# Patch projection ahead of the mixing blocks, in the score banks, with earlier folds

## What was changed

The patch projection of the next group (`tokens`) moves from behind the second mixing block to ahead of the first, and its two banks come from the score ring instead of proj. On ScalarE the fold is cut in two halves and moves from behind the turned probabilities to the copies of v (in the body one half ahead of v0 and one ahead of v1, in the first part both behind v3); the copy of h1 to h2 and the copy of tok0 move ahead of o00. On VectorE the tok1 copy, its statistics and moments move ahead of o01 and pT11, the output sum h2 of the first half behind `normed("a")`, and qk7 is copied before the row sums of strips 0 and 1. On TensorE the first transposes of z go ahead of the second output projection. The carried waits (two tiny matmuls each) ahead of the first scores block and of the second mixing block are gone; their semaphore waits stand before the last matmul of the block ahead (values 1, output projection 0). `keep_busy` writes to a mix bank.

```diff
--- before.py
+++ after.py
@@ -305,12 +305,13 @@
             ("qk0", "c", 1), ("qk1", "c", 1), ("qk2", "c", 1), ("qk3", "c", 1), ("qk4", "c", 1), ("fqk0", "f", 1),
             ("fqk1", "f", 1), ("qk5", "c", 1), ("fv0", "f", 1), ("fv1", "f", 1), ("qk6", "c", 1), ("qk7", "c", 1),
             ("v0", "c", 1), ("v1", "c", 1), ("v2", "c", 1), ("v3", "c", 1), ("wo0", "f", 1), ("wo1", "f", 1), ("out0", "c", 1),
-            ("tok0", "n", 1), ("tok1", "n", 1), ("out1", "c", 1)],
+            ("out1", "c", 1)],
             last=[("fqk0", "f", 1), ("fqk1", "f", 1), ("fv0", "f", 1), ("fv1", "f", 1), ("u00", "m", 1), ("u01", "m", 1),
                   ("u10", "m", 1), ("u11", "m", 1), ("u20", "m", 1), ("u21", "m", 1), ("wo0", "f", 1), ("wo1", "f", 1)]
             + [(f"u{n}{half}", "m", 1) for n in range(3, SLOT_TILES) for half in range(2)])
         score = Ring(nc, ctx, "score", [("fs0", "f", 1), ("fs1", "f", 1),
-                                        ("s0", "c", 1), ("s1", "c", 1), ("s2", "c", 1), ("s3", "c", 1)],
+                                        ("s0", "c", 1), ("s1", "c", 1), ("s2", "c", 1), ("s3", "c", 1),
+                                        ("tok0", "n", 1), ("tok1", "n", 1)],
                      last=[("ranksA", "m", 1), ("tableA", "m", 1), ("fs0", "f", 1), ("fs1", "f", 1), ("d0", "m", 1),
                            ("d1", "m", 1), ("d2", "m", 1), ("d3", "m", 1), ("ranksB", "m", 1), ("d4", "m", 1),
                            ("d5", "m", 1), ("tableB", "m", 1)] + [(f"d{n}", "m", 1) for n in range(6, SLOT_TILES)])
@@ -754,12 +755,10 @@
                 if f is not None:
                     for r in range(STRIPS):
                         minus_max("f", of_strip(r), r, part, strip_ring[r], f"fs{r}", f)
-                    for r in range(2):
-                        row_sums("f", of_strip(r), r, f)
                 if c is not None:
                     qk_out(part, 7)
                 if f is not None:
-                    for r in range(2, STRIPS):
+                    for r in range(STRIPS):
                         row_sums("f", of_strip(r), r, f)
                 if c is not None:
                     for b in range(2):
@@ -786,24 +785,30 @@
                         proj.wait_read(dve, part, f"wo{j}")
                         stats("2", x2, j)
                     moments("2", f)
-                if c is not None:
+
+                def mixed_and_turned():
                     from_ring(mix, part, "o01", oT[:, 0, KO // 2:], lambda bank: bank[:].rearrange("p (a t) -> p a t", t=P))
                     from_ring(turn, part, "pT11", probsT[:, 1], lambda bank: bank[:].rearrange("p (m t) -> p m t", t=P))
+
+                if c is not None and n is None:
+                    mixed_and_turned()
                 if f is not None:
                     dve.wait_ge(kept_stored, per_group(16, f, 16))
                     normed("2", z2, x2, f)
-                if c is not None:
-                    h2_out(part, 0)
-                    from_ring(mix, part, "o11", oT[:, 1, KO // 2:], lambda bank: bank[:].rearrange("p (a t) -> p a t", t=P))
                 if n is not None:
                     if c is not None:
                         dve.wait_ge(h1_moved, per_group(1, c, 1))
-                    from_ring(proj, part, "tok1", h1[:, 1], lambda bank: bank[:, 0:HID])
+                    from_ring(score, part, "tok1", h1[:, 1], lambda bank: bank[:, 0:HID])
                     for j in range(2):
-                        proj.wait_read(dve, part, f"tok{j}")
+                        score.wait_read(dve, part, f"tok{j}")
                         stats("a", h1, j)
                     moments("a", n)
+                    if c is not None:
+                        mixed_and_turned()
                     normed("a", z, h1, n)
+                if c is not None:
+                    h2_out(part, 0)
+                    from_ring(mix, part, "o11", oT[:, 1, KO // 2:], lambda bank: bank[:].rearrange("p (a t) -> p a t", t=P))
                 if c is not None:
                     h2_out(part, 1)
                 if f is not None:
@@ -1093,13 +1098,13 @@
                                          bias=column("bv", k))
                 ins.then_inc(mix.emptied_of(part, f"fo{j}"), 1)
 
-            def fold(part):
+            def fold(part, mine):
 
                 if part.kind != "start":
                     for j in range(2):
-                        proj.wait_read_in_previous(act, part, f"tok{j}")
+                        score.wait_read_in_previous(act, part, f"tok{j}")
                 act.wait_ge(features_landed, per_group(32, part.n, 32))
-                act.activation(folds[:], by_fold, ACT.Copy).then_inc(folds_ready, 1)
+                act.activation(folds[:, mine], by_fold[:, mine], ACT.Copy).then_inc(folds_ready, 1)
 
             def hnT_out(part):
 
@@ -1157,10 +1162,15 @@
                         exps("f", of_strip(r), part, strip_ring[r], f"fs{r}", D2 ** -0.5)
                 if c is not None:
                     for b in range(2):
+                        if part.kind == "body":
+                            fold(part, slice(b * FOLD // 2, (b + 1) * FOLD // 2))
                         from_ring(proj, part, f"v{b}", v_sb[:, b], lambda bank: bank[:])
                     for b in range(2):
                         exps("c", of_bank(b), part, score, f"s{b}", D1 ** -0.5)
                         from_ring(proj, part, f"v{2 + b}", v_sb[:, 2 + b], lambda bank: bank[:])
+                    if part.kind == "first":
+                        for half in range(2):
+                            fold(part, slice(half * FOLD // 2, (half + 1) * FOLD // 2))
                 if f is not None:
                     even_image_blocks(part, ("fpT00", "fpT01"), fprobsT)
                     fo_out(part, 0)
@@ -1173,25 +1183,28 @@
                     exps("c", of_bank(3), part, score, "s3", D1 ** -0.5)
                     for g in range(2):
                         from_ring(turn, part, f"pT0{g}", probsT[:, g], lambda bank: bank[:].rearrange("p (m t) -> p m t", t=P))
-                if c is not None:
-                    from_ring(mix, part, "o00", oT[:, 0, 0:KO // 2], lambda bank: bank[:].rearrange("p (a t) -> p a t", t=P))
-                    from_ring(turn, part, "pT10", probsT[:, 0], lambda bank: bank[:].rearrange("p (m t) -> p m t", t=P))
-                if n is not None and c is not None:
-                    fold(part)
-                if c is not None:
+
+                def move_rows():
 
                     if f is not None:
                         act.wait_ge(residual_kept, per_group(2, f, 2))
                     act.activation(h2[:], h1[:], ACT.Copy).then_inc(h1_moved, 1)
-                    from_ring(mix, part, "o10", oT[:, 1, 0:KO // 2], lambda bank: bank[:].rearrange("p (a t) -> p a t", t=P))
+
                 if n is not None:
                     if c is not None:
+                        move_rows()
                         act.wait_ge(h1_moved, per_group(1, c, 1))
-                    from_ring(proj, part, "tok0", h1[:, 0], lambda bank: bank[:, 0:HID])
+                    from_ring(score, part, "tok0", h1[:, 0], lambda bank: bank[:, 0:HID])
                     if part.kind == "start":
                         act.wait_ge(qkv_landed[1], 16)
                         by_kind = qkv_raw[:].rearrange("p k (m c s) -> p k s m c", m=PAIRS, s=3)
                         act.activation(qk_w[:, 1, :, 0], by_kind[:, 1, 0], ACT.Copy).then_inc(qk_sorted, 1)
+                if c is not None:
+                    from_ring(mix, part, "o00", oT[:, 0, 0:KO // 2], lambda bank: bank[:].rearrange("p (a t) -> p a t", t=P))
+                    from_ring(turn, part, "pT10", probsT[:, 0], lambda bank: bank[:].rearrange("p (m t) -> p m t", t=P))
+                    if n is None:
+                        move_rows()
+                    from_ring(mix, part, "o10", oT[:, 1, 0:KO // 2], lambda bank: bank[:].rearrange("p (a t) -> p a t", t=P))
                 if f is not None:
                     z2T_out(part)
                 if n is not None:
@@ -1201,7 +1214,8 @@
 
             store_patches(act, 0)
             load_features(act, 0)
-            fold(Part("start"))
+            fold(Part("start"), slice(0, FOLD // 2))
+            fold(Part("start"), slice(FOLD // 2, FOLD))
             work(Part("start"))
             act.wait_ge(qk_sorted, 3)
             act.wait_ge(v_sorted, 2)
@@ -1259,17 +1273,17 @@
                 pe.matmul(bank[0:32, 0:2], identity[:, 0:32], identity[:, 0:2], start=True, stop=True)
 
             def tokens(part):
-                pe.wait_ge(folds_ready, per_group(1, part.n, 1))
+                pe.wait_ge(folds_ready, per_group(2, part.n, 2))
                 for j in range(2):
-                    proj.wait_empty(pe, part, f"tok{j}")
-                carry_wait(proj.bank(part, "tok0"))
+                    score.wait_empty(pe, part, f"tok{j}")
+                carry_wait(score.bank(part, "tok0"))
```

(104 more changed lines are left out.)

## The computation

```python
h = patches(x) @ W_tok                                  # 32 images x 64 tokens x 256
h = h + attn16(layernorm(h), W_qkv, W_out)              # 16 heads of 64: "c" phase
u = layernorm(h)
h = h + block(u)       # block: attention with 16 heads of 16 ("f" phase), then top-1 of 8 experts
# attn16: softmax(q k^T / 8) v, per image, then @ W_out (1024 x 256)
# block:  x2 = u + attn(ln1(u)) + bo;  x2 + expert[argmax(ln2(x2) @ gate_w)](ln2(x2))
```

## Baseline

| | |
|---|---|
| median of 3 runs | 723.02 us (722.27 to 725.21) |
| profiled execution, its own time | 724.99 us |
| its span | 723.2 us |
| PE busy | 662.5 us (92%) |
| PEld busy | 542.8 us (75%) |
| DVE busy | 368.0 us (51%) |
| ACT busy | 221.1 us (31%) |
| POOL busy | 197.7 us (27%) |
| share of PE in the chain that ended last | 78% |

### One profiled run, no edit

How to read it: one execution, slowest core, us unless ns; L and a number is a source line. 1 busy time by engine, 2 the same in 40 slices (tenths; PEclk the granted TensorE clock), 3 DMA queues, 4 the chain that set the end, 5 groups by cost and what they waited for, 6 DMA issues and landing times.

```text
span 723.2 us, 16359 instructions
## 1 busy us (share of the span) xinstructions
PE 662.5 (92%) x6507; PEld 542.8 (75%) x6507; DVE 368.0 (51%) x920; ACT 221.1 (31%) x454; POOL 197.7 (27%) x266
## 2 busy tenths in 40 slices
PE   1697999999999999999999999996888989999995
PEld 1574785886886787688588588675787979999994
DVE  0235258457646846835844854777543733333331
ACT  0213235424523624533542453351221101111110
POOL 2152004204212310410420421230432152243412
PEclk9989999999999999999999999997799979999998
DMA  7961040041022013023004000002993499999500
GB/s 181 315 186 26 17 116 3 31 110 21 29 86 44 29 44 87 0 65 95 0 29 129 1 29 1 2 31 69 381 376 135 144 382 377 382 366 347 186 16 1
DMA packets 47255, 88.02 MB, mean 122 GB/s; under 512 B 2782, under 2 KB 35071, under 8 KB 45296
## 3 DMA queue, kind: packets, MB, share of 16 engines
q1 hardware_dynamic: 42672, 76.55, 32.8%
q0 software_dynamic: 3632, 9.37, 3.9%
q10 hardware_dynamic: 912, 1.57, 0.8%
HBM read 74.89 MB, written 13.50 MB: 122 GB/s over the span
## 4 chain that ended last, share of the span: by engine, by line
PE 78%; DVE 10%; DMA 4%; issue 3%; ACT 2%; POOL 1%; ACTq 0%; DVEq 0%; POOLq 0%
PE proj L1254 37%; PE score L1254 11%; PE proj L1318 6%; PE proj L1269 6%; PE turn L1367 3%; DVE max_f L662 3%; PE mix L1403 3%; PE mix L1385 2%; PE score L1336 2%; PE score L1353 2%; DVE fprobs L664 1%; DMA patches<-patch_rows 1%; DVE sum_f L669 1%; ACT probsT L1069 1%; PE turn L1280 1%
## 5 line engine op out<-in xcount | busy, mean ns | idle before, releaser
L1254 PE MATMUL proj<-zT,qk_w 128*128 128x256 f32 x512 | 119.1, 387 | 1.4 <-ACT zT L1069 1.4
L1254 PEld LDWEIGHTS proj<-zT,qk_w 128*128 128x128 f32 x512 | 96.6, 193 | 17.0 <-issue 2.0
L1254 PE MATMUL proj<-slot_inT,stream_w 128*128 128x128 f32 x736 | 89.6, 282 | 4.4 <-DVE slot_inT L964 4.4
L1254 PEld LDWEIGHTS proj<-slot_inT,stream_w 128*128 128x128 f32 x736 | 88.6, 198 | 6.4 <-DVE slot_inT L964 5.5
L1254 PE MATMUL score<-stream_w,midT 128*128 128x256 f32 x368 | 87.8, 394 | 0.0
L1254 PEld LDWEIGHTS score<-stream_w,midT 128*128 128x128 f32 x368 | 71.5, 199 | 9.7
L1224 ACT ACTIVATE midT<-proj,b_now 128x128 f32<-128x128 f32 x92 | 26.3, 369 | 144.6 <-PE proj L1254 144.6
L508 POOL TENSOR_TENSOR fprobs<-fprobs,rsum_f 128x512 f32<-128x512 f32 x32 | 32.7, 1043 | 126.4 <-DVE rsum_f L671 126.4
L1318 PE MATMUL proj<-v_w,zT 128*64 128x512 f32 x256 | 60.0, 601 | 2.9 <-DVE qkT L695 2.9
L1254 PE MATMUL proj<-out_w_sb,oT 128*128 128x256 f32 x256 | 59.8, 387 | 1.4 <-ACT h L1069 0.6
L595 POOL DMA_INDIRECT tower_out<-slot_out,token_of x23 | 25.3, 1099 | 117.9 <-DVE slot_out L990 113.3
(11 more groups left out here) (193 smaller groups left out, 1058.6 us busy)
## 6 DMA issues: line engine op xcount, KB each, us to landing
stream_w<-in_L_ffn_w SPq DMA_DIRECT2D x46, 1024.0 KB, 12.3
image_rows<-in_x SPq DMA_DIRECT2D x8, 768.0 KB, 5.3
patches<-patch_rows SPq DMA_DIRECT2D x7, 768.0 KB, 4.3
features<-patches SPq DMA_DIRECT2D x14, 384.0 KB, 4.9
kept_rows<-kept SPq DMA_DIRECT2D x8, 512.0 KB, 2.8
qkv_raw<-in_L_attn_W_qkv SPq DMA_DIRECT2D x2, 1536.0 KB, 8.4
tok_w_sb<-in_L_tok_W SPq DMA_DIRECT2D x2, 768.0 KB, 10.7
out_w_sb<-in_L_attn_W_out SPq DMA_DIRECT2D x1, 1024.0 KB, 12.5
```

Of the source, the lines that this page charges most:

```text
L1254: ins = pe.matmul(out_ap, lhsT, rhs, start=(n == 0), stop=(n == len(pairs) - 1))
```

## Measured

Run time went down by 1.5%.

| | before | after |
|---|---|---|
| median | 723.02 us (720.60 to 725.21, 5 runs) | 711.11 us (710.87 to 714.51, 5 runs) |
| profiled execution: time, span | 724.99, 723.2 us | 713.00, 711.2 us |
| PE busy | 662.5 us (92%) | 656.7 us (92%) |
| share of PE in the chain that ended last | 78% | 88% |

The ratio of after to before is 0.985, with a 95% interval of 0.982 to 0.988.

What follows compares the result with a forecast made beforehand. TensorE was taken to set the end, busy 57.37 of a body's 58.40 us. Bodies 6.0, final part 0.5 and first part 4.3, less 0.3 for a new wait, gave about 10.5: 712.5 us, range 709.0 to 717.0.

Steps and rivals of the forecast that it cites:

- The qk7 copy: In a body, ahead of the second values block: copying qk7 ahead of two row sums removes a 0.42 us gap.
- The pairs of waiting matmuls: In TensorE's stream: two pairs vanish, an estimated 0.15 us each, though the waits left may give some back.
- the 0.36 us wait for ScalarE's probsT: In a body, ahead of the first mixing block: with the projection in between, this 0.36 us gap goes.
- deduction of 0.3 us for the whole kernel: At the out projection: a new small wait, as VectorE takes tok1 and its statistics before o01; 0.3 us subtracted.
- The first part: First part of the group loop: gap, clock and waits around z together give 4.3 us.
- the 2.90 us wait for probsT: First part, the largest gap, at 69.55: about 2.6 us of its 2.90 go.
- the low clock behind it: First part, around and behind the gap: granted clock of 0.85 and 0.84 costs about 1.3 us, which goes.
- waits around z: First part: 0.4 us gained from waits around z.
- The folds: First part, on ScalarE: both start near 63.9 and end near 66.9, 0.3 behind the turns ending at 66.6.
- body and final part: Group loop: 1.0 us a body, 6.0 over six; final part about 0.5 from the qk7 copy and one pair.
- The chance of 0.92 for "faster": Whole kernel: faster 0.92, same 0.05, slower 0.03, beside a forecast of 712.5 us.
- The rival: Each part: VectorE and ScalarE, serving h1 ahead of mixing banks, hold TensorE 2 us; some 728 us; slower given 0.03.

## Review

### Why the prediction was right in its sum, and where its terms were off

The forecast was 712.5 us, and the kernel takes 711.11. The main cause of the gain is that waits and waiting matmuls left TensorE's stream in the group loop. Six bodies went from 350.27 to 342.42 us at full clock, 7.85 of the 12.0 us between the two profiled spans; the first part gave 3.60 and the final part 0.61. A chain of kernels, each with one more step of the change than the one before it, divides the 7.85:

| step | six bodies, us | what it gave |
|---|---|---|
| before | 350.27 | |
| qk7 copied ahead of two row sums | 346.49 | 3.78 |
| two pairs of waiting matmuls gone (and folds early) | 344.69 | 1.80 |
| score banks for the projection, old place | 343.39 | 1.30 |
| projection ahead of the mixing block | 342.42 | 0.97 |

The steps of such a chain add up by construction. That the first two are real terms is shown from the other end: undone alone in the changed kernel, they cost 3.77 and 1.79 us.

**The qk7 copy was the largest term, and undersized.** The forecast took the 0.42 us of idle time that the profile shows in each body ahead of the second values block, where TensorE waits for VectorE's copy of qk7. Put back alone the late copy costs 0.63 a body and 0.62 in the final part, and the early copy put alone into the kernel before gave 3.78 + 0.61 = 4.39 us. The distances between block starts had the full size: in the kernel before, the two values blocks take 4.22 us to the start of what follows them (286.53 to 290.75), without the wait 3.59. The second block started 0.56 us late, and took another 0.07 more than usual to the next start.

**The pairs of waiting matmuls were sized right in the bodies.** A pair is two tiny matmuls that only hold the waits of the block behind them. The forecast took 0.15 us each and feared that the waits left in the stream would give some of it back. With both pairs put back the six bodies took 1.79 us more, 0.15 a pair: the waits ahead of a block's last matmul cost nothing measurable here. In the final part, where the forecast also counted one pair, its removal gave nothing: 54.60 us without it and 54.59 with it, as a later wait for VectorE was 0.81 us without it and 0.64 with it. In the first part two pairs went, about 0.3 us by the same 0.15 each (an estimate), for which the forecast had no term.

**In the bodies, moving the projection was worth much less than the wait that it covers.** The forecast expected the 0.36 us wait for ScalarE's probsT, ahead of the first mixing block, to go. It does go, and with the order put back it returns at 0.36. With the hand-over between the blocks it is worth 0.42 us a body, from the last `wo` block (the small attention's output projection) to the first mixing block. But the net is 0.97 us in six bodies, 0.16 each. The forecast looked for the new wait at the first output projection, where VectorE has tok1 and statistics ahead of o01. None arose there. It arose at the second: formerly the projection ran between the second mixing block and its output projection and covered the copies of o10 and o11. Now the output projection starts 0.10 us after VectorE has copied o11 (307.91 to 308.01), and the stretch from the z2 transposes to the next part takes 5.53 us instead of 5.27. The forecast's deduction of 0.3 us for the whole kernel stands against 0.26 in each body. A block that covers one wait had been covering another.

**The banks were missed as a term.** The forecast gave them no price. With the projection at the new place but in proj banks a body takes 58.30 us, practically the 58.38 of before: TensorE waits 1.17 us, six times, for VectorE to read the output of the `wo` blocks out of the same two banks. So banks and place are one measure: 7.39 us for the banks at the new place, 1.30 at the old, where they spare the second output projection a wait for the bank of tok0. The Trainium skill, page Perfetto Trace Analysis, section Matmuls, advises that independent matmul groups rotate through different PSUM banks, so that the reading of one overlaps with the next; the trace agrees in the bodies, with a wait of 1.17 us in one choice of banks and none in the other.

**The first part: right mechanism, gain too high.** The forecast was 4.3 us, the traces show 50.76 - 47.16 = 3.60. It had 2.6 us for the 2.90 us wait for probsT, 1.3 for the low clock behind it and 0.4 for waits around z. The wait shrank to 1.16 rather than 0.3, which gave 1.74. The folds did end as foreseen (at 65.15, 0.2 us after the turns), but the score banks were still held by the last scores, which VectorE finished reading at 65.97. With proj banks the wait was 0.28 us. The idle time around z fell by 0.16 us (0.62 + 0.72 before, 0.52 + 0.66 after), not 0.4, and by block starts by hardly anything: 11.07 us before and 11.04 after for projection, second output projection and z transposes together. The clock did recover in the profiled execution: 1.00 in both windows behind the wait, where it had been 0.85 and 0.84, and from the mixing behind the wait to the second mixing it took 5.92 us instead of 7.19, the 1.27 that was forecast. This is not sure, though. In two kernels with the same code around this wait (one with the late qk7 copy, which this part does not have, one with the pairs put back), a wait of the same length (1.15 and 1.16 us) was followed by a clock of 0.72, and the projection took 1.4 us longer. Behind the wait of 2.90, which four kernels had, 1.27 to 1.81 us were lost in every trace: the stretch of 5.92 us took 7.19 to 7.73. So the recovery is worth about 1.3 us in some executions and nothing in others.

Here, unlike in the bodies, the place of the projection is the main term. With the order put back alone the first part took 49.69 us, 2.53 more. About half of that is the clock, which comes back only sometimes.

**What the forecast left out cancelled.** The start was 1.25 us shorter and the stretch behind the routing matmul 1.24 longer, with the clock at 0.61 instead of 0.68. The start owes this to the execution and not to the change: the kernel before with nothing but the qk7 copy moved has the same start code and began its first part at 36.51 us, where the kernel before itself began it at 38.41 and the changed one at 37.16. The first projection took 5.45 us in the four traces whose filler matmuls ran on without a wait for a transfer, and 7.14 in the four where such a wait of 0.47 to 0.69 us broke them. For the stretch behind the routing matmul no run separates a cause. All kernels showed 24.6 to 26.5 us in it, and in the experts 189.2 to 195.7 at a clock of 0.99 to 0.96; that both are the clock's variation is argued and not shown.

An undersized body and final part (7.85 and 0.61 against 6.0 and 0.5) and an oversized first part (3.60 against 4.3) thus landed within 1.4 us of the result. That closeness is luck: the bodies' sum hides a qk7 term 0.21 us a body too small, an unpriced 0.22 for the banks, and a cover lost in every body. The chance of 0.92 for "faster" did not fit the number beside it either, if a gain of 2% is asked: 712.5 us is 1.5% below 723.02, and the measured gain is about as large.

The rival, that VectorE and ScalarE serving h1 ahead of the mixing banks would hold TensorE 2 us a part, did not occur. From the first mixing block to its output projection a body takes 2.22 us (300.10 to 302.32), and took 2.27 before. The 0.26 us at the second output projection is not it: VectorE stood idle for 0.72 us before its copy of o11, waiting for the mixing. Nor is the 1.17 us with the proj banks, a wait for the output of the `wo` blocks.

### What to carry to other kernels

Before moving a block in a stream that is nearly all busy, list what it covers where it stands and who empties its banks where it goes: here the cover given up cost 0.26 of the 0.42 us won in each body, and the wrong banks would have cost 1.23. Look first for a copy that another engine does behind work that could wait; moving one gave 4.39 of the 12.0 us. Size a gap by the distance of block starts, not by the idle time that a row prints. What is taken out ahead of a later wait is won only if that wait does not grow by as much.

### What the runs showed of the hardware

- The same instructions in the experts took 189.2 us at a mean granted clock of 0.99 and 195.7 at 0.96, in kernels that differ only long before them. A difference of 1.8 us in the group loop did not show in the medians of four and five such runs (711.65 against 711.11). In the group loop, at 1.00, the same step put in and taken out measured 3.78 and 3.77 us, another 1.80 and 1.79.
- A wait of 1.16 us behind one of 0.82, in the first part, was followed by a full clock in one trace and by a clock of 0.72 in two others. A wait of 0.28 in the same place was followed by a full clock in one trace, and a wait of 2.90 by a stretch that took 7.19 to 7.73 us instead of 5.92 in all four.
- A pair of tiny matmuls that carries waits costs 0.15 us of TensorE's stream though its row shows 0.22, and a wait whose event is already past costs nothing measurable ahead of a block's last matmul.
- A values block that had to wait for VectorE took 0.07 us more to the start of the next block than one that had not (1.87 against 1.80, half of 3.59), on top of the wait itself.
